# A routed feed-forward stage: finer waits, a later split of the second weights, and a fourth buffer of gathered rows

## The diff under test

`gate_up(u, 1)` waits until the previous unit's `h[:, 0]` is there, and no longer for `h[:, 1]` too (bank 1 is read by `h_gate` alone). `w2_high` and `w2_low`, the split of the second weights, move in ScalarE's and VectorE's lists from between `h[:, 0]` and `h[:, 1]` to after the split of `h`. `xg` gets a fourth buffer, in the memory of `blank`, which is free once the table is filled and is cleared by GpSimd then; rows are gathered three units ahead instead of two, and their lists are loaded a unit earlier, into 10 buffers instead of 8.

```diff
-RAW1, LISTS, XGS = 3, 8, 3
+RAW1, LISTS, XGS = 3, 10, 4
...
-        xg = [sb(f"xg{i}", [P, 3, D]) for i in range(XGS)]
+        xg = [sb(f"xg{i}", [P, 3, D]) for i in range(XGS - 1)]
+        xg.append(blank[:].rearrange("p n c -> p (n c)")[:, 0:3 * D].bitcast(F32).rearrange("p (t d) -> p t d", t=3))
...
-            for n in range(4):
+            for n in range(5):
                 load_list(Unit(n))
             for r in range(STATIC):
-                if r + 4 == STATIC:
+                if r + 5 == STATIC:
                     sp.wait_ge(c_plan, PLAN)
-                early_stage(load_list, r + 4)
+                early_stage(load_list, r + 5)
...
-            pool.wait_ge(const_pool, CONSTS)
-            gather(Unit(0))
-            gather(Unit(1))
+            nc.gpsimd.memset(xg[XGS - 1], 0.0).then_inc(const_pool, 1)
+            pool.wait_ge(const_pool, CONSTS + 1)
+            for n in range(XGS - 1):
+                gather(Unit(n))
             for r in range(STATIC + 2):
-                early_stage(gather, r + 2)
+                early_stage(gather, r + XGS - 1)
                 stage(scatter, r - 2)
...
                 early_stage(x_low, r + 1, (2,))
-                stage(w2_low, r)
                 stage(h_rest, r)
                 stage(h_low, r)
+                stage(w2_low, r)
...
                 early_stage(x_high, r + 1, (2,))
-                stage(w2_high, r)
                 stage(silu_rest, r)
                 stage(h_high, r)
+                stage(w2_high, r)
                 stage(y_out, r - 1)
...
                 if m == 0:
                     wait(pe, silu_s, u.n * 2)
+                elif m == 1:
+                    wait(pe, h_s, u.n * 3 - 2)
                 else:
                     wait(pe, h_s, u.n * 3)
```

More of the change, by code:

```diff
@@ L582, in _ @@
             nc.gpsimd.memset(of_expert[:], 0.0).then_inc(const_pool, 1)
-            for i in range(XGS):
+            for i in range(XGS - 1):
                 nc.gpsimd.memset(xg[i][:], 0.0).then_inc(const_pool, 1)
@@ L936, in _ @@
                 early_stage(x_low, r + 1, (2,))
-                stage(w2_low, r)
                 stage(h_rest, r)
                 stage(h_low, r)
+                stage(w2_low, r)
             def late(u):
                 h_gate(u)
-                w2_low(u)
                 h_rest(u)
                 h_low(u)
+                w2_low(u)
             def next_over(u):
@@ L1076, in late @@
                 silu_gate(u)
-                w2_high(u)
                 silu_rest(u)
                 h_high(u)
+                w2_high(u)
                 y_out(u)
@@ L1263 @@
 DVE_CONSTS = 13 + len(CAP_STEPS)
-CONSTS = 19 + PADS // BLANKS + XGS + 3 * NSENT
+CONSTS = 19 + PADS // BLANKS + XGS - 1 + 3 * NSENT
 NOVERS = 2 * E + 2 * MAX_OVER
```

## The program it belongs to

```
xs = x[tok]                                    # rows in order of their expert
gu = ragged_dot(xs, gate_up_proj^T, group_sizes)   # 512 -> 384
gate, up = split(gu, 2)
hact = silu(gate) * up                         # 192 values
y = ragged_dot(hact, down_proj^T, group_sizes) # 192 -> 512
out = zeros_like(x).at[tok].add(y * w[:, None])
```

## Baseline

| what | before |
|---|---|
| time, median of 3 | 847.46 us |
| the profiled execution, time | 845.49 us |
| the profiled execution, span | 843.7 us |
| PE busy, whole span | 689.4 us (82%) |
| DVE, ACT, POOL busy, whole span | 556.1, 454.4, 518.3 us |
| PE busy in 245 to 345 us, 345 to 445 us | 96.32, 96.13 of 100 us |
| PE busy in 445 to 545, 545 to 645, 645 to 745 us | 92.37, 91.14, 91.24 of 100 us |
| DVE, ACT, POOL busy in 545 to 645 us | 72.19, 66.26, 63.83 of 100 us |
| share of DMA engines busy in 545 to 645 us | 0.99, at 244 GB/s |

### Profiler output for the unedited kernel

How to read it: one execution, slowest core, us unless ns; L and a number is a source line. 1 busy time by engine, 2 the same in 40 slices (tenths; PEclk the granted TensorE clock), 3 DMA queues, 4 the chain that set the end, 5 groups by cost and what they waited for, 6 DMA issues and landing times. The chain is left out here.

```text
span 843.7 us, 15268 instructions
## 1 busy us (share of the span) xinstructions
PE 689.4 (82%) x4278; PEld 565.0 (67%) x4278; DVE 556.1 (66%) x1308; ACT 454.4 (54%) x885; POOL 518.3 (61%) x461
## 2 busy tenths in 40 slices
PE   5998898843048999999999999899988999899740
PEld 2555454422048999888898888888877888787630
DVE  5687788766127776766677777777777676776620
ACT  3544444320026666666776767676766667667520
POOL 6046666667463887787786666666666666666440
PEclk9998899875559999999999999999999999999965
DMA  8997875530465999999999999999999999999657
GB/s 298 382 360 247 276 255 170 203 122 7 135 180 148 219 252 227 225 248 231 230 251 253 266 253 265 253 224 257 254 240 232 257 225 248 250 232 235 126 109 162
DMA packets 107557, 189.93 MB, mean 225 GB/s; under 512 B 33521, under 2 KB 35441, under 8 KB 106065
## 3 DMA queue, kind: packets, MB, share of 16 engines
q1 hardware_dynamic: 74274, 125.61, 48.3%
q0 software_dynamic: 33200, 63.35, 37.0%
HBM read 143.40 MB, written 56.24 MB: 237 GB/s over the span
## 5 line engine op out<-in xcount | busy, mean ns | idle before, releaser
L1224 PE MATMUL bank<-xh,w1h 128*128 128x256 f32 (+7 forms) x768 | 229.2, 298 | 21.0 <-DVE h L896 11.4
L1226 PE MATMUL bank<-xh,w1l 128*128 128x256 f32 (+7 forms) x768 | 220.5, 287 | 0.0
L1225 PE MATMUL bank<-xl,w1h 128*128 128x256 f32 (+7 forms) x768 | 220.4, 287 | 0.0
L610 POOL DMA_INDIRECT xg<-normed_tokens,list x145 | 159.3, 1099 | 63.9 <-issue 44.4
L594 POOL DMA_INDIRECT list_table<-token,slot x112 | 113.5, 1014 | 93.7 <-DVE token L765 62.5
L1224 PEld LDWEIGHTS bank<-xh,w1h 128*128 128x128 f32 x768 | 147.8, 192 | 26.2 <-issue 25.8
L619 POOL DMA_INDIRECT out_rows<-ys,list x73 | 114.8, 1572 | 69.4 <-ACT ys L1041 52.6
L619 POOL DMA_INDIRECT second_sum<-ys,list x70 | 114.2, 1631 | 69.9 <-ACT ys L1041 46.6
L913 DVE TENSOR_TENSOR xl<-bank,xh 128x448 fp32r<-128x448 f32 (+3 forms) x145 | 84.4, 617 | 98.0 <-ACT xh L1048 57.8
L1225 PEld LDWEIGHTS bank<-xl,w1h 128*128 128x128 f32 x768 | 148.0, 193 | 0.0
L1226 PEld LDWEIGHTS bank<-xh,w1l 128*128 128x128 f32 x768 | 147.7, 192 | 0.0
(11 more groups left out here) (210 smaller groups left out, 1122.3 us busy)
## 6 DMA issues: line engine op xcount, KB each, us to landing
raw<-in_w SPq DMA_DIRECT2D x195, 256.0 KB
raw<-in_w2a SPq DMA_DIRECT2D x65, 256.0 KB
ctxT_s<-in_ctxT SPq DMA_DIRECT2D x16, 768.0 KB
ctx_s<-in_ctx SPq DMA_DIRECT2D x16, 768.0 KB
raw<-in_w2b SPq DMA_DIRECT2D x65, 128.0 KB
list_table<-blank SPq DMA_DIRECT2D x30, 256.0 KB
x_in<-in_x SPq DMA_DIRECT2D x16, 224.0 KB
out_rows<-x SPq DMA_DIRECT2D x16, 224.0 KB
```

Source lines behind the costliest of these rows:

```text
L610: pool.indirect_dma_start(xg[u.on(XGS)][0:u.m, t, :], None, normed, bass.IndirectOffsetOnAxis(ap=lists[u.on(LISTS)][0:u.m, t, 0:1], axis=0 ...
L1224: pe.matmul(bank[m][:, 0:W], wh, mh, start=(c == 0), stop=False)
L1225: pe.matmul(bank[m][:, 0:W], wh, ml, start=False, stop=False)
L1226: mm = pe.matmul(bank[m][:, 0:W], wl, mh, start=False, stop=(c == DK - 1))
```

## On the chip

About level: a run takes 0.41% more time than it did.

The kernel after the change takes 849.44 us (median of 21 runs, 846.69 to 851.79), beside 845.32 us for the kernel before in the same sessions. The ratio is 1.0041, with a 95% interval of 1.0031 to 1.0052: slower by about 3.5 us. The profiled executions have spans of 848.1 us after and 843.7 us before.

What follows compares the result with a forecast made beforehand. TensorE bounds three-tile units, a ScalarE-VectorE circle also limits two-tile ones. Gains of 7 to 9 us there and 2 or 3 us in three-tile units, less about 1 us at the end: 847.5 - 9 = 838.5 us, range 828 to 848.

Steps and rivals of the forecast that it cites:

- The circle of ScalarE and VectorE: Two-tile units: engines exchange work in 8.28 us turns; the move saves 0.15 to 0.2 us each, 7 to 9 us.
- TensorE's idle share in the two-tile part: Two-tile units, about 45: the share of time TensorE stands idle was to go from 9% to about 7%.
- The waits of TensorE: Two-tile units: 17.8 us of waits ending with h_rest and 7.4 us with gathers vanish, but most turn into others.
- The three-tile units: Units with three tiles: the circle is shorter than TensorE's work, so 2 or 3 us of h waits come back.
- its one term for the start: Start: clearing the fourth buffer falls into GpSimd's wait for the first list, so it costs nothing.
- The end: Loop at the end, behind the static units: loses about 1 us.
- The strongest way to a loss: Gathers lengthen the DMA queue and the down product waits for w2l: 0.1 us a unit more, 852 us; slower 0.08.

## Looking back

### Why the prediction was wrong

**What happened.** The forecast was 838.5 us, 9 us faster than 847.5; the kernel became about 3.5 us slower than the 845.32 us that more runs gave for the one before. Two parts of the change are at work. Moving the split of the second weights gained 11.4 us in the two-tile units, and cost about 4.5 us in the first units, 3.3 us in the next three-tile units and about 3.7 us at the end, so it is worth about nothing in sum: with the move and the finer wait alone the ratio to before was 0.999 (0.9967 to 1.0013). The longer lead of the gathers adds a stall of about 4.5 us at the start, and that makes the kernel slower: with a pause put into the first burst and nothing else changed, the ratio fell from 1.0041 to 0.9994 (0.9975 to 1.0013).

**The circle of ScalarE and VectorE: right, and mis-sized.** The prediction said that two-tile units are set by a circle of ScalarE and VectorE, that the move takes 1.41 us of VectorE's work out of it and puts 1.25 us of ScalarE's in, and that 0.15 to 0.2 us a turn remain, 7 to 9 us in all. The turns went from 8.49 to 8.22 us and from 8.22 to 7.96 us, 0.26 us each, 11.4 us over 43 steps. The terms were a little off. From `h_gate` to `h_rest` VectorE took 572.20 - 570.49 = 1.71 us before and 593.68 - 593.27 = 0.41 us after, so 1.30 us came out; the two casts of w2h overlap and took ScalarE from 587.04 to 588.08 us, so 1.04 us went in. The `h_gate` of that step, timeline before:

```profile
570.49 0.38 DVE L890 TENSOR_TENSOR h<-sg,bank 128x224 f32<-128x224 f32 x1
```

TensorE's idle share in the two-tile part fell from 9% to 5%, further than the 7% forecast. With the move confined to two-tile units the kernel took 830.95 us, 0.9861 of before.

**The waits of TensorE were not worth their length: right.** It said that most of the 25 us of TensorE's waits for `h` and for gathers would turn into others. They vanished from the profile; 16.3 us of waits for `w1l`, the low part of the next unit's first weights, took their place. With the longer lead and the finer wait but no move, they turned into 33.3 us of waits for `w1l`, and two-tile steps stayed at 8.49 and 8.23 us.

**The three-tile units: the step that failed first.** It said that the circle is shorter than TensorE's work there, so that these units would gain 2 or 3 us. TensorE was 96% busy there, and "shorter" was never added up. Before, the casts of w2h stood in ScalarE's wait for the last product, at no cost (timeline before):

```profile
304.06 0.63 ACT L1060 CAST w2h<-raw 64x512 fp32r<-64x512 f32 x1
306.70 0.45 ACT L1025 ACTIVATE sg<-bank 64x336 f32<-64x336 f32 x1 [2.01 <-PE bank L1226]
...
312.60 0.55 PE L1206 MATMUL bank<-ident,xg 112*128 112x112 f32 x4
```

After, that wait is still there, empty, and the casts stand behind it, ahead of all that TensorE needs next (timeline after):

```profile
317.24 0.45 ACT L1027 ACTIVATE sg<-bank 64x336 f32<-64x336 f32 x1 [2.61 <-PE bank L1230]
318.80 0.76 ACT L1033 CAST hh<-h 128x672 fp32r<-128x672 f32 x1 [1.11 <-DVE h L899]
319.46 0.62 ACT L1061 CAST w2h<-raw 128x512 fp32r<-128x512 f32 x1
319.98 0.62 ACT L1062 CAST w2h<-raw 64x512 fp32r<-64x512 f32 x1
320.50 1.82 ACT L1043 ACTIVATE ys<-bank,list 112x512 f32<-112x512 f32 x3
322.23 0.95 ACT L1050 CAST xh<-bank 128x448 fp32r<-128x448 f32 x2
322.85 1.16 DVE L915 TENSOR_TENSOR xl<-bank,xh 128x448 fp32r<-128x448 f32 x2 [0.83 <-ACT xh L1050]
323.62 0.57 PE L1208 MATMUL bank<-ident,blank 112*128 112x112 f32 x4 [0.30 <-DVE xl L915]
```

TensorE's turning of the third tile now waits for `xl`. From the start of the `sg` above to this turning it took 5.90 us before and 6.38 us after, and the step 10.69 us instead of 10.19 us. With the move kept out of the three-tile units the steps were back at 10.18 us. In the smaller three-tile units, 11 to 20, a gain of 2.2 us came, about as forecast, but it is not the move's and not surely the finer wait's: with the longer lead alone it was 2.8 us, with the move kept out of these units 3.1 us. What makes it is open.

**The start: a term that was missing.** Nothing in the prediction covers units 1 to 4, which took 41.44 us instead of 32.09 us; its one term for the start, that the clearing of the fourth buffer costs nothing, held (`w1l` of unit 1 at 250.71 us and 250.48 us before). About half of the loss is the move: 36.57 us with the move and no longer lead, 36.92 us with the lead and a pause, 32.18 us with the move kept out of these units. With the pause TensorE waited 2.8 us for `xl` at unit 2 and then ran its first matmuls at 0.52 us where 0.34 us is usual, the granted clock being 0.50 from 262.6 to 265.6 us, the lower of its two levels (1.2 instead of 2.4 GHz). Before the change it waited 2.45 us at this place and the clock stayed at 1.00. The other half, 4.5 us, is the burst of gathers. The readers of TensorE's first products started up to 7.8 us late while GpSimd issued gathers back to back, and at most 0.1 us late when it paused. By the Trainium skill, "Perfetto Trace Analysis", section "Tensor Engine Instruction", the end of a matmul record is computed and not observed, and the semaphore goes out only when PSUM has acknowledged the writes. The late readers fit that, but the trace can't say whether the products or only the signals were late.

**The end: a term that was too small.** It gave the loop at the end 1 us; the stretch from the first weights of the loop's unit to the end took 5.0 us more. The last static unit before and after:

```profile
800.58 0.46 PE L1237 MATMUL bank<-w2h,hh 128*80 128x512 f32 x1 [3.36 <-DVE hl L904]
800.87 0.40 PE L1238 MATMUL bank<-w2l,hh 128*80 128x512 f32 x1
```

```profile
798.16 0.49 DVE L906 TENSOR_TENSOR hl<-h,hh 128x320 fp32r<-128x320 f32 x1 [0.58 <-DVE h L899]
...
799.86 0.69 DVE L929 TENSOR_TENSOR w2h<-raw,w2h 64x512 fp32r<-64x512 f32 x1
800.64 0.68 PE L1241 MATMUL bank<-w2h,hh 128*80 128x512 f32 x1 [4.75 <-issue]
801.12 0.63 PE L1242 MATMUL bank<-w2l,hh 128*80 128x512 f32 x1
```

Here no other unit's products hide the split of w2: the down product has to wait for it, about 1.9 us behind `hl`, and after 4.75 us of idle TensorE runs its matmuls at 0.63 us instead of 0.40 us: from 800.6 to 805.5 us the granted clock was 0.50, and 1.00 in the kernel before, where it had been idle for 3.36 us. The wait is worth 0.6 us and the slower matmuls 2.6 us. The loop's unit pays for the exposed split once more: from the end of its gate and up products to its down product it took 4.3 us instead of 2.1 us. With the move and no longer lead the stretch took 51.9 us, and with the old order put back at the end 49.3 us.

**The strongest way to a loss, as the prediction named it, was another one.** It feared that saturated DMA engines would only lengthen the queue of gathers and that the down product would wait for the split, 0.1 us in every unit, 852 us in all. The second came true in the last units alone. That 852 us lies near the 849.44 us measured is luck. Two-tile steps were as long with the longer lead as without it (8.49 us alone, 8.22 us with the move), and the longer lead with a pause cost nothing measurable (0.9994, beside 0.999 without it).

### What to carry to other kernels

Work that moves out of one engine's part of a circle and into another's is to be priced for each kind of unit by itself: first steps, large units, small units and the last one, since what fills a wait in one is bare in another. Here the same move was worth -0.26 us a step with two tiles and +0.5 us with three of 112 rows, and kept to the first it made the kernel 1.4% faster. A deeper buffer also changes the start: look at what the first burst of transfers runs beside, and pause it if the first products are late.

### What the runs showed of the hardware

While GpSimd issued up to 18 indirect gathers with breaks of mostly 0.3 us, what waited for TensorE's first three products started 3.9, 7.8 and 7.2 us after their records ended; with nine gathers and then a pause the gaps were at most 0.1 us. The other profiles agree. In the three other kernels whose first 15 gathers went out without a wait, the second and third readers were 1.5 to 6.0 us late; in the three where GpSimd waited for a free buffer after 12, the third was at most 0.15 us late. In three of the four with late readers, VectorE's started 0.02 to 1.4 us behind the end of the last gather of the burst; in the fourth it started within the burst. The mechanism is open: the same density of gathers was not tried beside later products, the gathers into the fourth buffer were never kept out of the burst alone, and each kernel has only one profile. Also open are 1.5 to 2.8 us by which unit 1 itself came later in four of the experiments' profiles, with the longer lead and without it, and what the confined move would give together with the longer lead and a pause, which was not run.
